# An attention stage inside a four-stage image kernel: three PSUM banks as one ring, row maxima a fixed 48 units ahead, the projection folded into the combining matmul, division and residual sums on GpSimd

### What does this kernel compute?

```python
# x: (4, 96, 56, 56); the stage's input is first normalised over groups of 3 channels,
# and its output is added to x (both outside this excerpt)
N, NUM_HEADS, hd = 56 * 56, 3, 16
qkv = tokens @ w_qkv.T                       # 3136 tokens per image
q, k, v = qkv                                # 3 heads of 16
attn = softmax(einsum('bhnd,bhmd->bhnm', q, k) * 96 ** -0.5)
out = einsum('bhnm,bhmd->bhnd', attn, v)
out = out @ w_proj.T + b_proj                # 48 -> 96
```

### What does the change do?

- Banks 5, 6 and 7 are one ring. Maxima, normalisation, Q/K/V, bias rows and combining take the next bank in TensorE's order; a use waits for the draining of the use three before it.
- The maxima run 48 units ahead, across the borders of heads, at 25 units in 13 steps. Bias rows are written for one query column at a time, four steps ahead of their first use. Ahead of the first step 48 units are computed in place of 175.
- The combining matmul's weights hold the projection, so it gives 96 output channels and the denominator in row 97. The projection matmul is gone. The bias enters by the denominator's row.
- GpSimd multiplies by the reciprocal (now broadcast to 96 partitions instead of 16) and adds to the residual, and it also normalises the input and computes the third bf16 part of Q and K. The sums for the mean move from VectorE to ScalarE, in seven pieces.
- Two key tiles of V are drained together.

```diff
@@ plan of the work
+UNITS = 175
+LEAD = 48
+TILE_ENDS = [4, 7, 11, 14, 18, 21, 25]
-def max_units(at):
-    return range(at * 175 // NS, (at + 1) * 175 // NS)
+def max_units(n):
+    upto = lambda k: min(LEAD + k * 25 // 13, NG * UNITS)
+    return range(upto(n), upto(n + 1))
+def rows_at(n):
+    return (n + 4) // 13 if n % 13 == 9 and (n + 4) // 13 < NROW else None
+def combined_at(n):
+    return n // 13 - 1 if n % 13 == 3 and n > 13 else None
+        def bank(*key):
+            return 5 + RING[key][0] % 3
@@ TensorE
+            def room(*key):
+                r = RING[key][0]
+                if r >= 3:
+                    _, by, count = USES[r - 3]
+                    e.wait_ge(free[by], count + 1)
-                if n >= 2:
-                    e.wait_ge(mx_red, n - 1)
-                e.matmul(PS[0:qn, 5 + n % 2, 0:T], Q[s][0:96, q0:q0 + qn], KK[s][0:96, i * T:i * T + T],
-                         start=True, stop=True).then_inc(mx_mm, 1)
+                room("max", v)
+                e.matmul(PS[0:qn, bank("max", v), 0:T], Q[s][0:96, q0:q0 + qn], KK[s][0:96, i * T:i * T + T],
+                         start=True, stop=True).then_inc(full, 1)
-                e.matmul(PS[0:32, 7, 0:T], comb[:], ev[:, qc % 2, :], start=True, stop=True).then_inc(b7_full, 1)
-            def add(g, qc):
-                e.wait_ge(scaled, g * NT + qc + 1)
-                e.wait_ge(b7_free, B7["add", g, qc])
-                e.matmul(PS[0:C, 7, 0:T], wp[:, g % 3, :], oh[:, qc % 2, :], start=True, stop=True).then_inc(b7_full, 1)
+            def combine(c):
+                room("comb", c)
+                e.wait_ge(o_out, c + 1)
+                e.matmul(PS[0:97, bank("comb", c), 0:T], wc[:, c // NT % 3, :], ev[:, c % 2, :], start=True,
+                         stop=True).then_inc(full, 1)
+            for v in range(LEAD):
+                maximum(v)
+            rows(0)
+            for n in range(NSTEP):
+                g, at = divmod(n, NS)
+                units = list(max_units(n))
+                if at % 13 == 0:
+                    e.wait_ge(*drained("rows", n // 13))
+                if n >= 2:
+                    e.wait_ge(s_exp, n - 1)
+                for i, t in enumerate(slot_tiles(at % 13)):
+                    a = scores(n, i, t)
+                    if i + 1 == len(slot_tiles(at % 13)):
+                        a.then_inc(s_mm, 1)
+                    if units:
+                        maximum(units.pop(0))
+                for v in units:
+                    maximum(v)
+                if combined_at(n) is not None:
+                    combine(combined_at(n))
+                if rows_at(n) is not None:
+                    rows(rows_at(n))
...
+                m = n - 3
+                if m >= 0 and m % 13 % 2 == 1:
+                    pv(m - 1)
+                    pv(m)
+                elif m >= 0 and m % 13 == 12:
+                    pv(m)
@@ ScalarE, after the exponential of step n
+                if combined_at(n) is not None:
+                    combine(combined_at(n))
+                if rows_at(n) is not None:
+                    rows(rows_at(n))
...
+                if n >= 3 and (n - 3) % 13 == 12:
+                    out(n - 3)
@@ VectorE: after each maximum, one of the five small steps of a finished column
+            for v in range(LEAD):
+                maximum(v)
+                behind(v)
+            for n in range(NSTEP):
+                g, at = divmod(n, NS)
+                for v in max_units(n):
+                    maximum(v)
+                    behind(v)
@@ GpSimd
+            def finish(g, qc):
+                b, h = divmod(g, 3)
+                cols = slice(qc * T, qc * T + T)
+                o, x = ost[0:C, g % 2, cols], xres[:, b % 2, cols]
...
+                e.tensor_tensor(o, o, rb[:, cols], ALU.mult).then_inc(scaled, 1)
...
+                e.tensor_tensor(x, x, o, ALU.add).then_inc(summed, 1)
@@ weights
+    wc = np.zeros((4, 32, 3, 97), np.float32)
+    wc[:, 0:16, :, 0:C] = np.moveaxis(t(v["L0_conv_w_proj"]).reshape(3, 16, C), 0, 1)
+    wc[:, 16, 0, 0:C] = np.asarray(v["L0_conv_b_proj"])
+    wc[:, 16, :, C] = 1.0
```

More of the change, by code:

```diff
@@ new lines, in row_tiles, with last_unit, prep_at @@
+def row_tiles(j):
+    c = j % NT
+    return range(TILE_ENDS[c - 1] if c else 0, TILE_ENDS[c])
+def last_unit(j):
+    return j // NT * UNITS + 7 * TILE_ENDS[j % NT] - 1
+def rows_at(n):
+    return (n + 4) // 13 if n % 13 == 9 and (n + 4) // 13 < NROW else None
+def combined_at(n):
+    return n // 13 - 1 if n % 13 == 3 and n > 13 else None
+def prep_at(n):
+    g, at = divmod(n, NS)
+    b, h = divmod(g, 3)
+    if h != 1 or b + 1 == NI:
+        return None
+    if at < 14:
+        return ("sum", b + 1, at // 2) if at % 2 == 0 else None
+    if 18 <= at < 32:
+        return ("square", b + 1, at // 2 - 9) if at % 2 == 0 else None
+    if at in (16, 34):
+        return ("mean" if at == 16 else "root"), b + 1, 0
+    if 44 <= at < 65 and at % 3 == 2:
+        return "qk", b + 1, (at - 44) // 3
+    if 65 <= at and at % 2 == 0:
+        return "v", b + 1, (at - 66) // 2
+    return None
@@ new lines, in ring_uses, with use @@
+def ring_uses():
+    n, freed = {}, {"act": 0, "dve": 0}
+    def use(by, *key):
+        n[key] = len(n), by, freed[by]
+        freed[by] += 1
+    use("act", "mean", 0, 0)
+    use("act", "root", 0, 0)
+    for t in range(NT):
+        use("dve", "qk", 0, t)
+    for i in range(len(V_PAIRS)):
+        use("act", "v", 0, i)
+    for v in range(LEAD):
+        use("dve", "max", v)
+    use("act", "rows", 0)
+    for s in range(NSTEP):
+        for v in max_units(s):
+            use("dve", "max", v)
+        if combined_at(s) is not None:
+            use("act", "comb", combined_at(s))
+        if rows_at(s) is not None:
+            use("act", "rows", rows_at(s))
+        item = prep_at(s)
+        if item and item[0] in ("mean", "root", "qk", "v"):
+            use("dve" if item[0] == "qk" else "act", *item)
+    use("act", "comb", NROW - 1)
@@ L215, in attention @@
         nm = sb("nm", [128, 25, 3], BF16)
-        small = sb("small", [128, 8])
-        s_, m_, v_, r_ = (small[0:C, i:i + 1] for i in range(4))
-        pm = PS[0:C, 7, 0:1]
+        sums, squares = sb("sums", [C, NT]), sb("squares", [C, NT])
+        small = sb("small", [C, 4])
+        m_, r_, i_ = (small[:, i:i + 1] for i in range(3))
         sems = Sems(chip, ctx)
@@ new lines, in bank, with filled, drained, moment @@
+        def bank(*key):
+            return 5 + RING[key][0] % 3
+        def filled(*key):
+            return RING[key][0] + 1
+        def drained(*key):
+            return free[RING[key][1]], RING[key][2] + 1
+        def pe(e):
+            def room(*key):
[3 more added lines that the diff above has]
+                    e.wait_ge(free[by], count + 1)
+            def moment(what, b):
+                src_, done = (sums, added_up) if what == "mean" else (squares, squared)
+                room(what, b, 0)
+                e.wait_ge(done, NT * (b + 1))
+                for t in range(NT):
+                    a = e.matmul(PS[0:C, bank(what, b, 0), 0:1], K["gn"][:], src_[:, t:t + 1], start=(t == 0),
+                                 stop=(t == NT - 1))
+                a.then_inc(full, 1)
+            def qk(b, t):
+                room("qk", b, t)
+                e.wait_ge(normed, NT * b + t + 1)
+                e.matmul(PS[0:C, bank("qk", b, t), 0:T], wqk[:], xg[:, t * T:t * T + T], start=True,
+                         stop=True).then_inc(full, 1)
+            def values(b, i):
+                room("v", b, i)
+                for j, t in enumerate(range(*V_PAIRS[i])):
+                    k0, kn = KT[t]
+                    a = e.matmul(PS[0:kn, bank("v", b, i), 48 * j:48 * j + 48], xg[:, k0:k0 + kn], wv[:], start=True,
+                                 stop=True)
+                a.then_inc(full, 1)
+            def maximum(v):
+                g, u = divmod(v, UNITS)
@@ L282, in rows @@
+                e.matmul(PS[0:qn, bank("max", v), 0:T], Q[s][0:96, q0:q0 + qn], KK[s][0:96, i * T:i * T + T],
+                         start=True, stop=True).then_inc(full, 1)
+            def rows(j):
+                room("rows", j)
+                e.wait_ge(neg, 5 * (j + 1))
                 n = 0
-                tiles = range(4 * i, min(4 * i + 4, 25))
-                for t in tiles:
+                for t in row_tiles(j):
                     kn = KT[t][1]
-                    a = e.matmul(PS[0:3, 7, n:n + kn], nm[:, t, :], K["identb"][:, 0:kn], start=True, stop=True)
+                    a = e.matmul(PS[0:3, bank("rows", j), n:n + kn], nm[:, t, :], K["identb"][:, 0:kn], start=True,
+                                 stop=True)
@@ L287, in rows, with scores @@
                     n += kn
-                a.then_inc(b7_full, 1)
+                a.then_inc(full, 1)
+            def scores(n, i, t):
+                g, at = divmod(n, NS)
+                k0, kn = KT[t]
```

(238 more changed lines are left out.)

299 lines of the change are left out of this document (63 added, 236 removed).

### Where does the old version spend its time?

One profiled execution on the slowest core, in us unless ns is written; L12 is line 12 of the kernel. 1 busy time (PEld: TensorE's weight loads), 2 busy tenths in 40 slices (PEclk: granted clock), 3 DMA queues, 4 the chain that ended last, 5 costly groups with the idle time before them and its releaser, 6 DMA issues. The chain is left out here.

```text
span 15963.2 us, 185834 instructions
## 1 busy us (share of the span) xinstructions
PE 13323.6 (83%) x38048; PEld 5659.3 (35%) x38048; DVE 14234.8 (89%) x19185; ACT 12002.9 (75%) x26293; POOL 12192.0 (76%) x6481
## 2 busy tenths in 40 slices
PE   7998979999999978999999987877777767777777
PEld 2222224444444433444444434533333333333333
DVE  6666649999999989999999995889999978999998
ACT  3555567878888867878888874588888858888886
POOL 0000039999999979999999992389999968999996
PEclk9999989999999989999999997989999988999998
DMA  1100014444444433444444432233333212333331
GB/s 24 21 14 17 6 50 121 121 122 121 120 120 120 120 100 115 121 121 122 120 119 120 119 111 64 56 85 90 86 88 88 86 45 84 88 88 88 86 87 46
DMA packets 543179, 1404.72 MB, mean 88 GB/s; under 512 B 135566, under 2 KB 191926, under 8 KB 539430
## 3 DMA queue, kind: packets, MB, share of 16 engines
q1 hardware_dynamic: 542034, 1392.84, 30.7%
HBM read 1311.24 MB, written 58.30 MB: 86 GB/s over the span
## 5 line engine op out<-in xcount | busy, mean ns | idle before, releaser
L1104 PE MATMUL PS<-Hc,ident 128*128 128x448 f32 x16128 | 7094.1, 579 | 1483.6 <-POOL Hc L1465 1410.0
L1456 POOL TENSOR_TENSOR Tr<-du,BC 128x1344 f32<-128x1344 f32 x2688 | 6906.6, 2570 | 34.8 <-DVE du L1309 34.7
L1104 PEld LDWEIGHTS PS<-Hc,ident 128*128 128x128 f32 x16128 | 3084.2, 200 | 5385.8 <-issue 2773.5
L1465 POOL TENSOR_TENSOR Hc<-Hr,BC 128x896 f32<-128x896 f32 (+2 forms) x2688 | 4418.4, 1644 | 283.9 <-DVE Hr L1361 272.9
L1218 ACT ACTIVATE PS<-dl,A 128x448 f32<-128x448 f32 x5376 | 3401.5, 633 | 1026.3 <-DVE Hr L1361 696.7
L1361 DVE TENSOR_TENSOR_SCAN PS<-PS,Tr 128x449 f32<-128x449 f32 x2688 | 2835.2, 1077 | 64.9 <-ACT PS L1218 57.2
L1361 DVE TENSOR_TENSOR_SCAN Hr<-PS,Tr 128x449 f32<-128x449 f32 x2688 | 2889.4, 1075 | 3.8 <-ACT PS L1218 2.9
L1361 DVE TENSOR_TENSOR_SCAN Hr<-Ar,PS 128x449 f32<-128x449 f32 x2240 | 2415.7, 1079 | 0.0
L1230 ACT ACTIVATE PS<-cs,lneps,A 128x448 f32<-128x448 f32 x2688 | 1933.4, 720 | 150.5 <-DVE Hr L1361 75.2
L1341 DVE SCALAR_TENSOR_TENSOR PS<-PS,Tr 128x448 f32<-128x448 f32 x2688 | 1649.6, 614 | 226.7 <-ACT PS L1230 204.0
L1368 DVE TENSOR_TENSOR Hc<-PS,BC 128x448 f32<-128x448 f32 x3136 | 1819.5, 603 | 0.0
(11 more groups left out here) (272 smaller groups left out, 15152.6 us busy)
## 6 DMA issues: line engine op xcount, KB each, us to landing
BC<-bcscratch SPq DMA_DIRECT2D x5376, 224.0 KB, 3.6
zscratch<-zst SPq DMA_DIRECT2D x84, 224.0 KB, 1.9
bcscratch<-rows SPq DMA_DIRECT2D x336, 56.0 KB, 1.7
z<-zscratch SPq DMA_DIRECT2D x28, 672.0 KB, 4.8
xg<-mid SPq DMA_DIRECT2D x12, 1176.0 KB, 8.1
xr<-mid SPq DMA_DIRECT2D x56, 168.0 KB, 2.7
rl<-rows SPq DMA_DIRECT2D x56, 168.0 KB, 3.4
Q<-part SPq DMA_DIRECT2D x72, 98.0 KB, 4.4
```

Of the source, the lines that this page charges most:

```text
L1104: e.matmul(PS[:, YB + c, 0:T], K["ident"][:], Hc[:, g % NHC, c, :], start=False, stop=(nn == 15)).then_inc(y_done, 1)
L1456: e.tensor_tensor(Tr[:, g % NTR] if ratio else Tr[:, g % NTR, :, 1:TW], du[:, q % 2], b, ALU.mult).then_inc(t_done, 1)
L1465: e.tensor_tensor(Hc[:, g % NHC, m:3], Hr[:, g % NH, m - FIRST_SB:3 - FIRST_SB, 1:TW], c_, ALU.mult).then_inc(hp_done, 1)
```

### How long did it take before?

| what | value |
|---|---|
| median of three runs | 15,955.8 us (15,936.5 to 15,960.8) |
| the profiled execution, its own time | 15,965.07 us |
| its span in the profile | 15,963.2 us |
| attention, first exponential to last | 205.6 to 2155.6 us |
| next stage's first instruction | 2192.9 us |
| busy from 205 to 2158 us: PE, DVE, ACT, POOL | 1766.0, 1242.7, 1126.8, 0.0 us |
| granted TensorE clock from 205 to 2158 us | 0.93 |
| maxima, DVE, first 2240 us | 2,016 full and 84 short ones, 1,208.2 us busy |
| projection matmuls, first 2240 us | 168 entries, 92.6 us busy |
| scaling by the reciprocal, DVE | 84, 50.6 us busy |
| residual sums, DVE | 84, 53.7 us busy |

### What was expected?

The prediction took TensorE to bind the attention loop once a third bank let VectorE work through PV. From 15,956 us it took 421 in the loop and 81 ahead of it, giving 15,454; it forecast 15,450 us, range 15,340 to 15,600.

### Did it help?

New time over old: 0.9683, so faster.

| | kernel before | changed kernel |
|---|---|---|
| median | 15,956.4 us | 15,445.6 us (15,436.5 to 15,452.6, 4 runs) |
| first to last exponential | 205.6 to 2155.6 us | 87.0 to 1644.6 us |
| first instruction of the next stage | 2192.9 us | 1680.3 us |

The kernel is faster: ratio 0.9683, 95% interval 0.9667 to 0.9698, that is 511 us. In the traces the attention stage ends 2192.9 - 1680.3 = 512.6 us earlier, which accounts for the difference of the medians. (What lies behind the attention stage took 13,770.3 us in the one profiled execution and 13,754.2 in the other; over all ten traces of this case it varies from 13,753.6 to 13,770.3, with the same instructions.) Of these, 118.6 us come ahead of the loop (205.6 - 87.0), 392.4 us in the loop (1,950.0 against 1,557.6 us, or 1.786 against 1.426 us a step) and 1.6 us behind it.

A forecast was written before the change was run, and what follows sets the result against it.

The forecast's parts named there:

- The loop: Attention score loop: 1.79 us a step falls to 1.40 us over 1,092 steps, 421 us less.
- TensorE binds in the loop: Score loop: with a third bank VectorE works through PV, so TensorE binds at 1.22 us a step.
- The 0.18 us a step for combining, rows, preparation and dips: Score loop: 0.1 us a step for combining, bias rows and preparation, 0.08 for clock dips and collisions.
- Ahead of the loop: Before the first step: 127 of 175 maxima go, at 0.635 us each, 81 us less.
- The seam: Between heads: the seam, with granted clock 0.50 and VectorE idle, disappears; no separate size given.
- The projection matmul: Score loop: the second matmul for the projection and its waits leave TensorE, included in the 1.40 us a step.
- The tail: After the loop: even, as the broadcast is larger and GpSimd replaces a TensorE and VectorE chain.
- The other side: Score loop: banks waiting for ScalarE's copies hold the clock at 0.50, kernel near 16,600 us; slower 0.03.

### Why was the prediction right, and which of its steps were off?

**The main cause.** The largest part of the 511 us comes from making three PSUM banks one ring. (A seam, below, is the stretch between two heads in which the kernel before writes the bias rows of all seven query columns.) With seams in both kernels, splitting the ring into two banks for the maxima and one for everything else made the kernel 230 us slower (15,500.1 to 15,730.5 us), and 231 us (15,619.2 to 15,849.7 us) when the projection was separate as well. Without seams the split cost 139 us. It does two things. In the steady steps VectorE can reduce through TensorE's PV matmuls: two steps take 2.52 us with three banks and 2.99 with two. And whatever goes matmul, copy, matmul through one bank no longer takes turns: ScalarE's seven copies of bias rows between two heads follow each other in 3.08 us, where in one bank the matmul and copy of each column took 1.2 us, VectorE idled for 7.5 us and the granted clock fell to 0.52. With split banks and seams 106 us of the loop ran at the granted clock of 0.50, with the ring and seams 14 us, in the kernel before 256 us.

**The total was right, 15,450 forecast and 15,445.6 measured, but two misses nearly cancelled, which is luck.** The loop was put at 1.40 us a step and took 1.426: 392 us gained, not 421. The work ahead of it was put at 81 us less and was 119 us less. One error of 29 us and one of 38 the other way leave 9.

**TensorE binds in the loop: right, its pair of steps a little too small.** Forecast were 0.89 us for PV and eight matmuls at 0.19, 2.43 us; measured were 2.52. From the last score or maximum matmul to the first PV matmul there are 0.28 us, not 0.19 (401.83 to 402.11 in the timeline of the changed kernel). The same 0.28 us could be read in the kernel before, from 238.61 to 238.89. Over 546 pairs the 0.09 us are 49 us. The 0.18 us a step for combining, rows, preparation and dips was close: a head without preparation took 126.6 us, 0.13 us a step above 1.26, and the three heads that prepare the next image 16.4 us more each, 0.045 us a step. The last head, which has 25 steps without maxima, took 9 us less. No dip of the clock came.

**Ahead of the loop: mis-sized.** The forecast took 127 maxima at the two-bank pace of 0.635 us and nothing else. With 175 maxima ahead, the changed kernel's first exponential came 69.7 us later, 0.55 us a maximum; the three banks had already brought that pace down. Writing the bias rows of all seven columns there added 2.3 us (156.7 to 159.0). Giving the maxima two banks and the rest one added 34.0 us on top (159.0 to 193.0); with only 48 maxima ahead it added 18.5. The last 12.6 us of the 118.6 (193.0 to 205.6) belong to what was not put back in any run. Nor is a maximum inside the loop free: with 175 maxima ahead the loop was 19 us shorter, so that computing only 48 ahead is worth 46 us in all.

**The seam: the step that was wrong.** The prediction counted the vanishing of the seam, with its clock of 0.50, as a source of the gain by itself, without a price of its own. With the ring, the seams put back cost 9 us for eleven. They cost 146 - 46 = about 100 us only where bank 7 alone served the rows (15,584.2 to 15,730.5 us, less the 46 that 175 maxima ahead cost with the ring). A run with split banks, 175 maxima ahead and no seams was not made, but the traces say the same: the eleven heads with a seam behind them took 91 us longer together (8.3 us each), and with the ring 8 us. In these kernels the seam was dear because of the bank. The seam of the kernel before is longer, as all its maxima are reduced there in one chain, and was not run with the ring.

**The projection matmul: named, not priced.** Its return cost 96 us with split banks, together with one more wait between VectorE and TensorE per column. Its two entries a column take TensorE about 0.9 us to the next matmul, 7 times in 11 heads about 70 us; the tail grew by 9.9 us, and VectorE's wait for each result, or more time at the granted clock of 0.50 (157 us against 109), is the likely rest.

**GpSimd.** Taking division and residual sum back to VectorE cost 40 us with the ring and 23 us with split banks. The Trainium skill, in "GPSIMD Engine Reference", section 4.1, gives VectorE as the choice for elementwise work, since GpSimd is about twice as slow with two inputs. The traces agree on the length: 1.131 us on GpSimd against 0.611 on VectorE for the same 96x448 product. The kernel gains from the slower engine all the same: GpSimd had nothing to do in this stage (208 us busy in 1,558), and the bank of a maximum comes free for TensorE only when VectorE has reduced it.

**The tail: right.** From the last exponential to the next stage 37.3 us became 35.7. The broadcast landed 7.1 us after its issue instead of 3.6, and 14 operations of GpSimd at 1.14 us replaced seven rounds of 3.04.

**What was not settled.** With 175 maxima ahead, the seams, the split banks, the division on VectorE and the separate projection all put back, the kernel took 15,849.7 us, and 108 us to the kernel before remain (99 in the traces). By the traces, about 48 us of it belong to the three heads that prepare the next image (36.4 us above a plain head in the kernel before, 20.4 in that run), 12.6 us lie ahead of the loop, the heads other than the last are otherwise about 4 us longer each before, and the last is 9 us shorter. 256 us of the loop before ran at the granted clock of 0.50, 157 us in that run; how much of the 99 us comes by way of the clock is open. The kernel before normalises in whole-image instructions (3.39 us for VectorE's sum, 2.82 for ScalarE's squares) that hold up every later maximum or exponential on their engine, and reduces all 25 tiles of maxima at the seam, a chain for which TensorE waited 2.6 us. Neither was run by itself. Nor was it run apart how much of the ring's gain is the third bank for the maxima and how much the end of the turns in bank 7.

**The other side.** The way in which it would have been slower, banks that wait for ScalarE behind an exponential and a clock held at 0.50, did not occur: the granted clock was 1.00 in the whole loop, and its matmuls waited some 4 us in all for another engine (its weight loads more, behind which earlier matmuls still ran). With split banks and seams the mechanism did appear: 0.52 in the 10 us around a seam. The Trainium skill, in "TensorE: Matmul & The Clock Gate", part 1, states that the gate has two levels, 1.2 and 2.4 GHz, and that activity releases the higher one. The trace of that kernel agrees: groups of bias rows with waits of 0.57 to 0.68 us between them were followed by scores 0.37 us apart instead of 0.19.

### What carries over to other kernels?

When an in-order producer and its consumer alternate over two buffers and the producer has another long job in between, give the fast pair buffers enough to work through that job (here a third one did it), and take them from buffers that rare uses hold alone: one ring for all of them served here better than a bank of its own for each. Price a longer period by what binds afterwards, with its small extras, as those that hid in waits before are then paid in full: the clean pair promised 0.47 us, the average pair gave 0.23. And before a stall is blamed on where it stands (a seam), look at what makes it long: eleven seams cost 9 us with the ring and about 100 us with one bank for their rows.

### What did the runs show of the hardware that was not expected?

- A reduction of 128x448 from PSUM is listed at 0.617 us, but ten in a row take 5.39 us: the next one starts before the listed end of the one before. With two banks the same stream ran at 0.635 us each.
- A matmul group that waits does not only lose its wait. After a seam of some 7.5 us with TensorE half idle, the clock stayed at the lower level into the following pair: eight PV entries took 1.72 us instead of 0.96. Even the short seam with the ring was followed by matmuls of 0.58 us.
- GpSimd's 168 operations on SBUF, 190 us of busy time, left VectorE's reductions from PSUM as long as they were: 0.619 us before, 0.618 after, for 128x448.
